# Down's last 48 rows padded to 128, the fifth tile of the last chunk multiplied whole, and the pieces in another order

### Which function is being tuned?

```python
def _L0_ffn_ref(x, lut, gate_idx, up_idx, down_idx):
    INTER = 688
    def _ghost_linear(x, idx, lut):
        w = lut[idx]
        return jnp.einsum('bsh,oh->bso', x, w)
    gate = _ghost_linear(x, gate_idx, lut)
    up = _ghost_linear(x, up_idx, lut)
    h = jax.nn.silu(gate) * up
    return _ghost_linear(h, down_idx, lut)
...
x = x + 0.5 * _L0_ffn_ref(_layernorm(x, axis=-1), ...)
x = x + _L0_attn_ref(_layernorm(x, axis=-1), ...)
x = x + 0.5 * _L0_ffn_ref(_layernorm(x, axis=-1), ...)
```

### What does the change do?

Three things. Down's weights of the last 48 rows lie in a tile of 128 partitions whose other rows are made zero (by a column of ones and zeros, `rows`, as a scale), and the early Down multiplies all 128 rows. In the last chunk of stage C the fifth tile of Down is multiplied whole from `hval`, so that its hi and lo parts are not made. The lists of pieces of TensorE, ScalarE, VectorE and GpSimd are put in another order, in the early part, in the steady iterations and at the end; of these, TensorE's steady iteration and the beginning of the early lists of TensorE and ScalarE are shown.

```diff
+        rows = sb("rows", [1])
...
-                rows = P if k < FULL else ILAST
                 pe.wait_ge(v1_h, u + 1)
                 need(pe, v1_zl, c + 1 if k == 0 else 0)
                 whole((k == 0, k == KI - 1),
-                      [(acc[c][:, t, :], hid1[0:rows, k % 2, c * CT + t * P:c * CT + (t + 1) * P], w_dr[0:rows, k, :])
+                      [(acc[c][:, t, :], hid1[:, k % 2, c * CT + t * P:c * CT + (t + 1) * P], w_dr[:, k, :])
...
                 for p in range(IP):
+                    if (s, c, p) == (1, NC - 1, IP - 1):
+
+                        pe.wait_ge(v_h[1], upto(IP, p, c + 1))
+                        q = SLOTS[TILES.index(("C", p))]
+                        whole((False, False), [(down_bank[1][:, t, :], hval[:, q, t * P:(t + 1) * P], w_dr[:, FULL - 1, :])
+                                               for t in range(TT)])
+                        pe.wait_ge(*lo_of("C", p, c + 1))
+                        continue
                     pe.wait_ge(a_hh[s], upto(IP, p, c + 1))
                     at = [(k, hid_at("AC"[s], k)) for k in (2 * p, 2 * p + 1) if k < FULL]
                     product((p == 0, False), [lo_of("AC"[s], p, c + 1)], tok(down_bank[s], w_down, hid, at))
...
             def steady(it):
                 a, b, c, f, d = it + AHEAD, it, it - 1, it - 2, it - 3
                 time_mix(b, 0)
+                time_mix(b, 1)
                 transposes(2, c, z12_tok, (a_xn2, c + 1))
                 down(1, d, it)
-                time_mix(b, 1)
+                time_mix(b, 2)
                 ck(c, 0, it)
-                time_mix(b, 2)
                 ck(c, 1, it)
-                transposes(3, f, z03_tok, (v_zl[3], f + 1))
                 ck(c, 2, it)
                 ck(c, 3, it)
+                transposes(3, f, z03_tok, (v_zl[3], f + 1))
                 cr(c)
                 gate_up(("C", 0), f, it)
                 cv(c, 0)
...
             early_transposes(0)
+            early_gate_up(0, 0)
             early_transposes(1)
-            early_gate_up(0, 0)
             early_gate_up(0, 1)
+            early_down(0, 0)
             early_gate_up(1, 0)
-            early_down(0, 0)
             early_down(0, 1)
+            early_down(0, 2)
             early_gate_up(1, 1)
-            early_down(0, 2)
+            early_gate_up(2, 0)
             early_down(0, 3)
             early_down(1, 0)
             early_down(1, 1)
-            early_gate_up(2, 0)
+            early_gate_up(2, 1)
             early_down(1, 2)
-            early_gate_up(2, 1)
+            early_gate_up(3, 0)
             early_down(1, 3)
-            early_gate_up(3, 0)
-            early_gate_up(3, 1)
             early_down(2, 0)
             early_down(2, 1)
+            early_gate_up(3, 1)
             early_down(2, 2)
+            early_gate_up(4, 0)
             early_down(2, 3)
-            early_gate_up(4, 0)
             early_down(3, 0)
             early_gate_up(4, 1)
+            early_gate_up(5, 0)
             early_down(3, 1)
-            early_gate_up(5, 0)
             early_down(3, 2)
             early_down(3, 3)
...
             def weight_hi(n):
 
                 act.wait_ge(v_sel, 3 * (n + 1))
+                if ORDER[n] == ("dn", IP - 1):
+
+                    act.wait_ge(g_rows, 2)
+                    split_hi(w_dr[:, FULL - 1], leaves[n % 2][:, 0, 0:C])
+                    act.activation(w_dr[:, FULL], leaves[n % 2][:, 0, C:], ACT.Identity, scale=rows[:, 0:1]).then_inc(a_whi, 1)
+                    return
                 for to, tree in split_of(n, 0):
                     ins = split_hi(to, tree)
                 ins.then_inc(a_whi, 1)
...
                 if stage != "M" and p == IP - 1:
                     need(act, g_zero, 1)
-                    split_hi(hid[0][:, hid_pair(tile)], values)
+                    if (stage, c) == ("C", NC - 1):
+                        split_hi(hid[0][0:ILAST, hid_pair(tile).start + 1], values[0:ILAST, 1])
+                    else:
+                        split_hi(hid[0][:, hid_pair(tile)], values)
                     split_hi(hid_tail[stage][HIROW:HIROW + ILAST], values[0:ILAST, 1]).then_inc(done, 1)
                 else:
...
             leaves_of(0, (7, 6))
             leaves_of(0, (5, 4))
             leaves_of(0, (0,))
-            decay()
             leaves_of(1, (7, 6))
-            early_normalise(0)
             leaves_of(1, (5, 4))
             leaves_of(1, (3, 2))
-            early_z_hi(0)
-            early_z_hi(1)
+            early_normalise(0)
             leaves_of(1, (1, 0))
-            early_normalise(1)
+            decay()
             leaves_of(2, (7, 6))
             weight_hi(0)
+            early_z_hi(0)
             leaves_of(2, (5, 4))
+            early_z_hi(1)
+            leaves_of(2, (3, 2))
+            early_normalise(1)
+            leaves_of(2, (1, 0))
+            weight_hi(1)
             early_z_hi(2)
-            leaves_of(2, (3, 2))
-            leaves_of(2, (1, 0))
+            leaves_of(3, (7, 6))
             early_z_hi(3)
-            weight_hi(1)
-            leaves_of(3, (7, 6))
+            early_silu(0, 0)
             leaves_of(3, (5, 4))
-            early_silu(0, 0)
             leaves_of(3, (3, 2))
-            early_silu(0, 1)
             leaves_of(3, (1, 0))
             weight_hi(2)
             leaves_of(4, (7, 6))
             leaves_of(4, (5, 4))
             leaves_of(4, (3, 2))
+            early_silu(0, 1)
+            early_silu(1, 0)
...
+            pool.memset(rows[:], 1.0).then_inc(g_rows, 1)
+            pool.wait_ge(g_rows, 1)
+            pool.affine_select(out=rows[:], in_=rows[:], compare_op=ALU.is_ge, fill=0.0, base=ILAST - 1,
+                               pattern=[[0, 1]], channel_multiplier=-1).then_inc(g_rows, 1)
...
                 if stage != "M" and p == IP - 1:
                     at, tail = hid_pair(tile).start, hid_tail[stage]
-                    pool.tensor_tensor(hid[1][:, at], whole[:, 0], hid[0][:, at].bitcast(F32), ALU.subtract)
+                    if (stage, c) != ("C", NC - 1):
+                        pool.tensor_tensor(hid[1][:, at], whole[:, 0], hid[0][:, at].bitcast(F32), ALU.subtract)
                     pool.tensor_tensor(tail[0:ILAST], whole[0:ILAST, 1], hid[0][0:ILAST, at + 1].bitcast(F32),
                                        ALU.subtract).then_inc(lo_of(stage, p, 1)[0], 1)
                 else:
...
```

More of the change, by code:

```diff
@@ L633, in _ @@
             gate_up(("A", 0), 1, -2)
-            time_mix(0, 0)
             gate_up(("A", 1), 1, -2)
             gate_up(("A", 2), 1, -2)
+            time_mix(0, 0)
             transposes(0, 2, z03_tok, (v_zl[0], 3))
             time_mix(0, 1)
+            down(0, 1, -1)
+            transposes(1, 1, z12_tok, (a_xn1, 2))
+            gate_up(("A", 0), 2, -1)
             time_mix(0, 2)
-            down(0, 1, -1)
-            gate_up(("A", 0), 2, -1)
             gate_up(("A", 1), 2, -1)
-            transposes(1, 1, z12_tok, (a_xn1, 2))
             gate_up(("A", 2), 2, -1)
+            transposes(0, 3, z03_tok, (v_zl[0], 4))
             att_out(0)
-            transposes(0, 3, z03_tok, (v_zl[0], 4))
             time_mix(1, 0)
+            time_mix(1, 1)
+            transposes(2, 0, z12_tok, (a_xn2, 1))
             down(0, 2, 0)
[L649 to L652, removed]
             gate_up(("A", 0), 3, 0)
             gate_up(("A", 1), 3, 0)
+            transposes(1, 2, z12_tok, (a_xn1, 3))
             gate_up(("A", 2), 3, 0)
-            cr(0)
[L657 to L661, removed]
+            time_mix(1, 2)
+            down(0, 3, 1)
+            ck(0, 0, 1)
+            ck(0, 1, 1)
+            att_out(1)
+            ck(0, 2, 1)
+            time_mix(2, 0)
+            cr(0)
+            ck(0, 3, 1)
             transposes(2, 1, z12_tok, (a_xn2, 2))
-            ck(0, 2, 1)
-            time_mix(2, 1)
-            ck(0, 3, 1)
             cv(0, 0)
@@ L668, in _ @@
             cv(0, 2)
+            time_mix(2, 1)
+            cv(0, 3)
             ck(1, 0, 2)
-            cv(0, 3)
+            time_mix(2, 2)
             ck(1, 1, 2)
-            time_mix(2, 2)
             ck(1, 2, 2)
-            cr(1)
             transposes(3, 0, z03_tok, (v_zl[3], 1))
             ck(1, 3, 2)
+            cr(1)
+            transposes(1, 3, z12_tok, (a_xn1, 4))
             gate_up(("C", 0), 0, 2)
-            gate_up(("C", 1), 0, 2)
-            transposes(1, 3, z12_tok, (a_xn1, 4))
-            gate_up(("C", 2), 0, 2)
             cv(1, 0)
-            att_out(2)
             cv(1, 1)
             cv(1, 2)
+            gate_up(("C", 1), 0, 2)
+            att_out(2)
+            gate_up(("C", 2), 0, 2)
             cv(1, 3)
@@ L691, in _ @@
             transposes(2, 6, z12_tok, (a_xn2, 7))
+            time_mix(7, 1)
             down(1, 4, 7)
+            time_mix(7, 2)
+            ck(6, 0, 7)
+            ck(6, 1, 7)
+            cr(6)
             transposes(3, 5, z03_tok, (v_zl[3], 6))
```

(230 more changed lines are left out.)

176 lines of the change are left out of this document (83 added, 93 removed).

### Where does the old version spend its time?

The page is one execution under the profiler, slowest core; times in us unless marked ns, Lnnn a source line. Parts: engine busy times, 40 slices in busy tenths (PEclk is TensorE's granted clock), DMA queues, the critical chain, the costliest instruction groups (busy, mean ns, idle before and its releaser), DMA issues. The chain is left out here.

```text
span 410.6 us, 7550 instructions
## 1 busy us (share of the span) xinstructions
PE 376.8 (92%) x2644; PEld 349.8 (85%) x2644; DVE 328.1 (80%) x586; ACT 285.9 (70%) x514; POOL 206.4 (50%) x284
## 2 busy tenths in 40 slices
PE   0287899998989999999999999999999999999996
PEld 0165788688988989999999999999999999999995
DVE  3999999635789989988989998998998999673422
ACT  5999997945686874874777686586497496536322
POOL 5400000596844563394567649539547555835333
PEclk9999999999999999999999999999999999999999
DMA  7910001120000000000000000000000000000000
GB/s 204 290 47 1 2 0 66 64 77 3 2 0 2 0 2 1 2 2 0 2 26 2 2 26 2 2 26 2 0 15 15 0 2 26 2 2 26 2 27 26
DMA packets 10245, 10.21 MB, mean 25 GB/s; under 512 B 1456, under 2 KB 8800, under 8 KB 10208
## 3 DMA queue, kind: packets, MB, share of 16 engines
q1 hardware_dynamic: 10208, 9.74, 7.5%
HBM read 7.64 MB, written 2.10 MB: 24 GB/s over the span
## 5 line engine op out<-in xcount | busy, mean ns | idle before, releaser
L1768 POOL TENSOR_TENSOR hid_lo<-hval,hid_hi 128x512 fp32r<-128x512 f32 x56 | 75.1, 1347 | 45.6 <-ACT hid_hi L734 45.5
L397 PE MATMUL gu<-z_hi,w_gu_hi 128*128 128x256 f32 (+1 forms) x264 | 68.0, 289 | 2.4 <-issue 1.2
L397 PE MATMUL gu<-z_hi,w_gu_lo 128*128 128x256 f32 (+1 forms) x264 | 65.1, 278 | 0.0
L734 ACT CAST hid_hi<-hval 128x512 fp32r<-128x512 f32 x68 | 41.8, 618 | 30.1 <-DVE hval L1250 21.2
L397 PEld LDWEIGHTS gu<-z_hi,w_gu_hi 128*128 128x128 f32 (+1 forms) x264 | 49.3, 187 | 3.4 <-issue 1.6
L744 ACT ACTIVATE leaf<-bits,lutb,lutd 128x512 f32<-128x512 int32 (+1 forms) x69 | 48.7, 776 | 3.4 <-DVE bits L1161 3.3
L397 PEld LDWEIGHTS gu<-z_hi,w_gu_lo 128*128 128x128 f32 (+1 forms) x264 | 49.3, 187 | 0.3
L397 PE MATMUL gu<-z_lo,w_gu_hi 128*128 128x256 f32 (+1 forms) x264 | 44.2, 278 | 0.1
L397 PEld LDWEIGHTS gu<-z_lo,w_gu_hi 128*128 128x128 f32 (+1 forms) x264 | 36.3, 187 | 0.3 <-DVE z_lo L1154 0.3
L397 PE MATMUL gu<-cmk_hi,w_ck_hi 128*128 128x256 f32 x128 | 35.1, 307 | 0.0
L1260 DVE TENSOR_TENSOR hval<-sil,gu 128x512 f32<-128x512 f32 x32 | 21.6, 678 | 13.9 <-POOL hid_lo L1768 9.9
(11 more groups left out here) (197 smaller groups left out, 1144.6 us busy)
## 6 DMA issues: line engine op xcount, KB each, us to landing
out<-xs SPq DMA_DIRECT2D x8, 256.0 KB, 2.1
w_sq<-in_square SPq DMA_DIRECT2D x5, 256.0 KB, 4.0
xs<-in_x SPq DMA_DIRECT2D x2, 512.0 KB, 4.9
xs<-in_x SPq DMA_DIRECT2D x4, 256.0 KB, 5.4
raw_ck<-in_wck SPq DMA_DIRECT2D x2, 512.0 KB, 4.3
raw_cv<-in_wcv SPq DMA_DIRECT2D x4, 256.0 KB, 3.6
idx_gu<-in_gate SPq DMA_DIRECT2D x5, 128.0 KB, 3.7
idx_gu<-in_up SPq DMA_DIRECT2D x5, 128.0 KB, 4.8
```

The source lines that it names most:

```text
L397: mm = pe.matmul(o, l, m, start=first, stop=last, skip_group_check=True)
L734: return act.copy(dst, src)
L1768: pool.tensor_tensor(hid[1][:, hid_pair(tile)], whole, hid[0][:, hid_pair(tile)].bitcast(F32), ALU.subtract).then_inc(lo_of(stage, p, 1)[0 ...
```

### What were the times without the change?

| | before |
|---|---|
| time, median of 3 runs | 412.42 us |
| the profiled execution | 412.37 us, span 410.6 us |
| TensorE (PE) busy | 376.8 us, 92% |
| VectorE (DVE) busy | 328.1 us, 80% |
| ScalarE (ACT) busy | 285.9 us, 70% |
| GpSimd (POOL) busy | 206.4 us, 50% |
| mean granted TensorE clock | 0.998 |

### What was predicted before the run?

TensorE was taken to set the time over most of the span. From 412.4 us, 1.0 for the end and 0.5 for the start's order were subtracted: 410.9 us, 8 times in 10 between 409.0 and 412.8.

### Faster or slower?

Run time stayed within half a per cent, up by 0.34%.

The changed kernel took 414.26 us (median of 12 runs, 412.58 to 414.99) beside 412.52 us for the kernel before on the same chips: a ratio of 1.0034, 95% interval 1.0024 to 1.0045. It is 1.4 us slower by the ratio and 1.7 us by the medians. The profiled execution took 414.44 us, its span is 412.7 us; the span before was 410.6.

A forecast was written before the change was run, and what follows sets the result against it.

The forecast's parts named there:

- The order of the start gives 0.5 us: Early part: ScalarE finishes the first weights earlier but the second quarter's transposes later; given a gain of 0.5 us.
- a later start as the way to slower: Early tokens' second half: z_hi of chunk 3 ends near 29.5, not 27.3 us; kernel 413.6 us; chance of slower 0.16.
- I give the padded rows nothing on TensorE: Down's 48 rows padded to 128: no TensorE time gained or lost, as the number of matmuls stays.
- The end is 1.0 us shorter: Last Down: fifth tile whole, one GpSimd subtraction fewer; tail products end near 406.3 instead of 407.3 us.
- An order can only do harm in the middle: Middle, TensorE busy 39.95 of 40 us: reordering pieces can win only near the start and around 100 us; no size given.

### Why was the prediction wrong?

I forecast 410.9 us, faster: 412.4 less 1.0 for a shorter end and 0.5 for the order of the start, nothing for the padded rows and no term for where the tensors lie. The kernel took 414.26 us beside 412.52 before.

**The main cause was not in the sum: the new column moved the other tensors, and split matmuls ran more slowly from the moved addresses.** The changed kernel allocates a column of 4 bytes in the middle of its on-chip tensors and so moves all later ones by 32 bytes, among them almost every activation that TensorE reads. With the column allocated behind all the others, and nothing else different, the kernel took 409.06 us, a ratio of 0.9911 to the kernel before against 1.0034 for the change as it stands: 5.1 us, more than the whole loss. Part of it is the clock at the start, which falls for a shorter or longer time from run to run: of the changed kernel the seven runs with a mean clock of 0.991 or 0.992 took 414.7 us on average, the five with 0.995 or 0.996 took 413.2, and with the column last five of six runs had 0.996 and took 409.1. At equal clock about 4 us are left for the addresses. The two traces agree: from 84 us on TensorE is busy for 314.1 us and not 317.9, with as many matmuls. The steps from one split gate and up matmul to the next take 115.5 ns on average in place of 118.7; more than half of them take 114 ns or less at the old addresses and one of 746 at the moved ones. I had read the line that allocates the column as costing nothing. In a kernel in which TensorE is busy for 39.95 of 40 us in the middle, 3 ns on a matmul go straight into the time.

**It is the address and not the offset within 64 bytes.** With the column at 64 bytes, which puts every tensor back on its old offset within 64 but 64 bytes further, the kernel took 414.14 us and the matmuls were as slow. The kernel before with a 4-byte column that nothing uses took 413.75 us, ratio 1.0026; there TensorE's own work behind 84 us grew by 1.8 us, of which shorter waits gave 1.1 back. Only these three places were tried, and why the old addresses are good is not shown. The products answered differently: at 32 and 64 bytes further the last gate and up product took 7.85 us where it took 7.57 before, and the split Down product of a middle chunk 3.63 and 3.51 where it took 3.67. In the first the activations are streamed and the weights, unmoved, held; in the second it is the other way round. But that is no rule: the second product of channel mixing streams its weights too, and its steps grew from 114.7 ns to 116.8 and 119.7. The unsplit products (eight records, 1.73 us) did not change. The Trainium skill ("SBUF — State Buffer", section "Operand start alignment") says that fp32 operands may start at any multiple of 4 bytes, that this is about legality, and that the runs behind it timed nothing; it has no price for an address, and this case shows one. The Trainium skill's "TensorE: Matmul & The Clock Gate" (section "Back-to-back issue gap") gives N / 2.4 + 2.5 ns from start to start for an isolated matmul at the full clock, which is 109 ns for 256 columns as an estimate, and says that a stream of weight loads and matmuls keeps another pace. Here each matmul has its weight load, and both 113 and 119 ns lie above the estimate.

**"The order of the start gives 0.5 us" had the wrong sign: it costs 1.8 us.** I let ScalarE's earlier first weights count as a gain. With the early lists alone put back (both kernels with the column at 64 bytes) the ratio fell from 1.0033 to 0.9990. In the new order TensorE does the first gate and up product ahead of the second half's transposes, and its first work starts at 15.8 instead of 13.2 us. That product runs at half pace (427 ns for a matmul of 512 columns, which is the level of 1.2 GHz, where 233 come later), so ScalarE waits 1.1 us for the transposes behind it, and the rounded values of the early tokens' last part are ready at 30.3 us instead of 27.3; I had expected 29.5. Afterwards the granted clock falls from 1.00 to 0.50, the same level, for 3.4 us at 31.0 us, behind a wait of 2.2 us, and again at 37.8 us, behind one of 2.0 us. The second fall lies where TensorE hardly waits any more: a product of 3.0 us took 4.55. With idle matmuls in these waits the clock stayed at 1.00 and the kernel took 413.10 us, 1.0 us less, so about half of the price of the start is clock. I had named a later start as the way to slower, at 413.6 us, but by its waits and without the clock. That this number lies within 0.7 us of the measured one is luck in part, since it left the addresses out. How much activity keeps the clock up can't be read from these traces: with the old start it also fell once, to 0.50 from 30.9 to 34.3 us, without cost.

**"I give the padded rows nothing on TensorE" was a term of 0 that measured 1.6 us.** The early Down of the last two tiles took 2.12 us a chunk with 48 rows in half of its matmuls and 1.73 with 128 in all, for four chunks. The number of matmuls was the same, and from that I had concluded the same time. What costs is the change of the row count: between matmuls of equal rows a step takes 216 ns, with 48 rows as with 128, and each change from the one to the other adds some 195 ns. A list of the groups of the kernel before had a trace of it: 402 ns on average for the matmuls of 48 rows and 384 for those of 128.

**"The end is 1.0 us shorter" was right, in its size and its path.** At the old addresses the stretch from the first matmul of the last gate and up product to the last eviction took 11.94 us (392.86 to 404.80) with the fifth tile whole and 12.94 us before, and TensorE did not wait for GpSimd's subtraction.

**"An order can only do harm in the middle" was wrong too, if by little.** At the old addresses the four steady iterations took 131.66 us in the new order and 132.33 in the old. Of the 0.67 us 0.43 is waits of TensorE that are gone; the rest is its own work, and what part of that the order has is not shown. With the column at 64 bytes the later part of the new order was 0.8 us slower than the old one (ratios 0.9990 and 0.9971). Why the order's gain depends on the addresses stays open.

So, at the old addresses and by the traces, against the kernel before: up to the first late transposes (the end of the early pieces, 84 us) -1.6 for the padding and +1.4 for all else, the order and its clock; from there to the last gate and up product -1.3; the end -1.0; together -2.5 us of span. By the medians of the runs it is 3.5 us and by the ratio 3.7, twice the 1.5 that I forecast and more. So even without the moved addresses only the end was forecast rightly; that 409.06 us would just have been inside my range is luck. The trace of the change as it stands, against the one with the column last, is 0.8 us longer to the first late transposes, which is the longer fall of the clock (the product at 37.8 us took 4.55 us and 3.72), and then, by the addresses, 1.4 us longer from there to the steady part, 2.15 from there to the last gate and up product and 0.3 after it: 4.6 us in all, 3.8 of them addresses.

### What carries over to other kernels?

When a change allocates something, compare the addresses of all tensors before and after, and put new small tensors behind the old ones; else each experiment measures the move too. On an engine that never waits, look at the distance between the starts of equal instructions, not at their durations and not at the idle time. A wait near the start can cost more than its own length, if the clock falls behind it and the slow stretch reaches into the part without waits. And what runs first runs at half pace here, so look at what stands behind it in the list and who waits for that.

### What did the runs show of the hardware that I had not expected?

- Matmuls of 256 columns on split fp32 values started mostly every 113 to 122 ns, and where the activations lay in the on-chip memory decided whether the short step occurred: it was 114 ns or less in 393 and 432 of some 745 steps of the gate and up products at the old addresses, and in 1 to 14 of them with the activations 32 or 64 bytes further.
- The same move made other products slower or faster: the Down product took 3.67, 3.63 and 3.51 us at 0, 32 and 64 bytes.
- Matmuls of 48 rows followed each other as fast as those of 128 (216 ns), but each change between the two cost some 195 ns: eight records with two changes took 2.12 us, and 1.73 us without.
- TensorE's first product ran at half pace (427 ns a matmul of 512 columns and not 233) in a stretch in which the clock column shows 1.00.
- The granted clock fell to 0.50 for 3.4 us at a time, behind waits of 2.2 and 2.0 us, and the changed kernel's runs differed by 1.4 us with it (mean clock 0.992 or 0.995).
